# Values and output products of an attention pair in other places of a decoder layer's program order

**Profile.** One profiled execution on the slowest core, in us unless ns is written; L12 is line 12 of the kernel. 1 busy time (PEld: TensorE's weight loads), 2 busy tenths in 40 slices (PEclk: granted clock), 3 DMA queues, 4 the chain that ended last, 5 costly groups with the idle time before them and its releaser, 6 DMA issues.

```text
span 1480.0 us, 28555 instructions
## 1 busy us (share of the span) xinstructions
PE 1310.6 (89%) x8960; PEld 984.6 (67%) x8960; DVE 865.3 (58%) x2800; ACT 742.2 (50%) x2168; POOL 576.1 (39%) x921
## 2 busy tenths in 40 slices
PE   1898999998999989898998989899899989996765
PEld 0666767676777767676776767677676767665533
DVE  2434445657666665657666565756666575755653
ACT  2454545554645555454555545455555546463321
POOL 1434353435353533435344343534344343523200
PEclk9999999999999999999999999999999999998955
DMA  6000011010101011010101011010101101010110
GB/s 225 8 8 8 15 38 28 26 40 14 55 12 49 25 38 30 23 51 14 49 17 47 23 30 42 14 50 17 50 25 39 30 21 46 14 42 17 44 46 15
DMA packets 42151, 51.32 MB, mean 35 GB/s; under 512 B 8595, under 2 KB 29203, under 8 KB 41747
## 3 DMA queue, kind: packets, MB, share of 16 engines
q1 hardware_dynamic: 42004, 49.50, 12.0%
HBM read 19.83 MB, written 4.19 MB: 16 GB/s over the span
## 4 chain that ended last, share of the span: by engine, by line
PE 72%; DVE 12%; POOL 6%; issue 4%; ACT 2%; DMA 0%; DVEq 0%; ACTq 0%; SPq 0%; POOLq 0%
PE bank L535 18%; PE bank L510 9%; PE y_bank L585 5%; PE bank L518 5%; PE bank L677 5%; PE bank L573 4%; PE bank L562 4%; PE bank L544 4%; PE bank L554 3%; PE bank L502 3%; PE bank L552 3%; PE bank L650 2%; POOL q_inv L488 2%; POOL probs L472 2%; PE bank L609 2%
## 5 line engine op out<-in xcount | busy, mean ns | idle before, releaser
L465 POOL TENSOR_TENSOR qk_rot<-qk_rot,rope_sin 128x512 f32<-128x512 f32 x128 | 163.6, 1278 | 479.4 <-DVE rope_sin L874 477.5
L472 POOL TENSOR_SCALAR probs<-probs,row_inv 128x128 f32<-128x128 f32 (+1 forms) x512 | 214.1, 439 | 196.8 <-DVE row_inv L890 195.2
L735 ACT ACTIVATE probs<-scores,neg_max 128x128 f32<-128x128 f32 (+1 forms) x512 | 225.8, 448 | 75.0 <-DVE neg_max L882 75.0
L793 ACT ACTIVATE m_probs<-bank 128x512 f32<-128x512 f32 x256 | 139.0, 596 | 212.7 <-PE bank L665 212.7
L882 DVE CUSTOM_DVE_ANT_0 scores<-bank,mask_s 128x128 f32<-128x128 f32 (+1 forms) x512 | 152.0, 352 | 120.7 <-PE bank L554 120.7
L746 ACT ACTIVATE probs_t<-bank 128x384 f32<-128x384 f32 x256 | 114.9, 494 | 107.5 <-PE bank L562 107.1
L898 DVE TENSOR_REDUCE m_max<-bank 128x2 f32<-128x512 f32 x256 | 164.1, 682 | 5.2 <-PE bank L650 5.0
L562 PE MATMUL bank<-ident,probs 128*128 128x128 f32 x768 | 113.5, 278 | 43.6 <-POOL probs L472 43.6
L535 PE MATMUL bank<-wqkv_high,x_t_high 128*128 128x512 f32 x384 | 140.6, 448 | 4.7 <-DVE h_rows L916 3.2
L488 POOL TENSOR_TENSOR q_inv<-q_ss,power 128x4 f32<-128x4 f32 x128 | 126.8, 1010 | 38.3 <-DVE q_ss L988 38.3
L585 PE MATMUL y_bank<-wout_s,o_t 128*128 128x256 f32 x512 | 135.0, 387 | 0.0
(11 more groups left out here) (147 smaller groups left out, 2374.3 us busy)
## 6 DMA issues: line engine op xcount, KB each, us to landing
fk_parts<-fk_high SPq DMA_DIRECT2D x128, 64.0 KB, 2.1
fq_parts<-fq_high SPq DMA_DIRECT2D x128, 64.0 KB, 2.1
x_in<-in_x SPq DMA_DIRECT2D x16, 256.0 KB, 2.7
z<-in_x SPq DMA_DIRECT2D x16, 256.0 KB, 2.7
c_in<-in_ctx_in SPq DMA_DIRECT2D x16, 256.0 KB, 2.7
fk_parts<-fk_low SPq DMA_DIRECT2D x64, 64.0 KB, 2.1
fq_parts<-fq_low SPq DMA_DIRECT2D x64, 64.0 KB, 2.1
out<-z SPq DMA_DIRECT2D x16, 256.0 KB, 2.1
```

Source lines behind the costliest of these rows:

```text
L465: nc.gpsimd.tensor_tensor(tile, tile, rope_sin[n % 2][:, :], ALU.add).then_inc(rot_done, 1)
L472: ins = nc.gpsimd.tensor_scalar(tile, tile, row_inv[:, n % STAT_SLOTS, t:t + 1], 1.0, ALU.mult, ALU.mult)
L735: ins = nc.scalar.activation(probs[:, n % P_SLOTS, lo:hi], scores[:, n % S_SLOTS, lo:hi], ACT.Exp, bias=neg_max[:, at, t:t + 1], scale=-1. ...
L793: nc.scalar.activation(m_probs[:, n % MP_SLOTS, :], ring.bank("m_again", b, m)[:, :], ACT.Exp)\
```

**Old kernel.**

| | before |
|---|---|
| median of 3 runs | 1479.32 us |
| profiled execution, its own time | 1481.75 us |
| span of the profile | 1480.0 us |
| mean granted TensorE clock | 0.956 |
| PE busy (matmul) | 1310.6 us, 89% |
| PEld busy (weight load, overlaps PE) | 984.6 us, 67% |
| DVE busy | 865.3 us, 58% |
| ACT busy | 742.2 us, 50% |
| POOL busy | 576.1 us, 39% |

**Computes.**

```
x = _layernorm(x + attn(x, W_qkv, W_out))          # softmax(mask(rope(q) rope(k)^T)) v, then W_out
x = _layernorm(x + xattn(x, ctx, ctx, Wq, bq, Wk, bk, Wv, bv))
x = _layernorm(x + ffn(x, ...))
# ffn: q_scaled = (q / |q| + query_embedding) * softplus(temperature), per head of 16
#      h = softmax(q_scaled k^T / 4) v
#      gates = softmax(h Wr^T + br), top 3 kept; sw = softmax(h Ws^T + bs)
#      out = (h * sum of masked gates) Wp^T + bp
```

**Patch.** Only places in the program order change. The mask follows the scores directly. The values of a pair stand behind the scores of the next pair and the routed scores, ahead of the first projection. The output products of the same pair come late in that same tick, where before they stood in the next tick ahead of its scores. The routed values move to the next tick, just ahead of the values, and their transposes back to late in that tick.

```diff
--- before.py
+++ after.py
@@ -71,12 +71,12 @@
         for p in range(PAIRS):
             put(t + p - 1, 8.0, "pair", b, p)
             put(t + p, 2.0, "scores", b, p)
-            put(t + p, 3.0, "mask", b, p)
+            put(t + p, 2.05, "mask", b, p)
             put(t + p, 3.5, "exp", b, p)
             put(t + p, 5.0, "norm", b, p)
             put(t + p + 1, 0.0, "turn", b, p)
-            put(t + p + 1, 6.0, "values", b, p)
-            put(t + p + 2, 1.5, "y", b, p)
+            put(t + p + 1, 2.3, "values", b, p)
+            put(t + p + 1, 8.5, "y", b, p)
         put(t + 3, 9.0, "cT", b)
         put(t + 4, 9.0, "xk", b)
         put(t + 6, 9.0, "xv", b)
@@ -103,14 +103,14 @@
             put(t + 17 + 2 * i, 0.5, "stack_k", b, i)
             put(t + max(19, 17 + 2 * i), 0.5, "stack_q", b, i)
             put(t + 21 + 2 * i, 9.6, "m_turn", b, i)
-            put(t + 24 + 2 * i, 7.5, "m_values", b, i)
-            put(t + 25 + 2 * i, 0.7, "m_back", b, i)
+            put(t + 25 + 2 * i, 2.25, "m_values", b, i)
+            put(t + 25 + 2 * i, 7.5, "m_back", b, i)
         for h in range(HALVES):
             put(t + 20 + h, 2.1, "m_scores", b, h)
             put(t + 23 + h, 2.2, "m_again", b, h)
             put(t + 23 + h, 3.2, "m_exp", b, h)
             put(t + 20 + h, 3.3, "m_max", b, h)
-        put(t + 23, 2.0, "v_copy", b)
+        put(t + 23, 2.6, "v_copy", b)
         put(t + 32, 0.8, "hT", b)
         put(t + 32, 5.5, "gate", b)
         put(t + 32, 9.7, "factor", b)
```

**Estimate beforehand.** The prediction took TensorE to bound the kernel, its matmuls busy for 89% of the span, with the gain to come from its waits. It summed 1479 - 20 - 20 + 18 = 1457 us, range 1432 to 1486.

**Effect.** The kernel now needs 4.5% more time.

| | before | after |
|---|---|---|
| median | 1477.76 us (4 runs) | 1544.27 us (4 runs, 1541.5 to 1549.83) |
| ratio to before | | 1.0453 (1.0426 to 1.0481) |
| span of the profile | 1480.0 us | 1539.7 us |
| mean granted TensorE clock | 0.956 | 0.942 |

The account below looks back on a forecast made before the run.

Parts of the forecast that it names:

- Fewer switches between narrow and wide products: TensorE's weight loads before values and routed-value transposes: one narrow block per step saves about 20 of 60 us of waits.
- Earlier scores halve the waits for probabilities: Before the probability transposes: scores, masks and exponentials start about 1 us earlier, so about half of 43.6 us goes, 20 us.
- The projection falls behind the masks' wait in the crowded tick: Bank ring: the projection after the values waits for the first masked scores; up to 16 x 1.5 = 24 us, charged 18.
- their departure from between the transposes and the scores: Output products leave the stretch between probability transposes and scores, so scores, masks and exponentials start about 1 us earlier.
- The strongest slow case: Late exponentials delay probabilities some 0.6 us in each of 64 steps with routed values: 1521 us, half 1500; slower 0.22.

**Why the prediction was wrong.**

In what follows a tick is one round of the program's list, from one pair's scores to the next; 8 ticks make a batch element, and tick 2 of each element is crowded with work of VectorE.

**The main cause.** The values and the output products moved together carry the whole loss. With those two moved and the routed values left where they were, the kernel took 1546.0 us; the full change took 1544.3 and the kernel before 1477.8. The move took TensorE's own work out of stretches in which it waits for chains of fixed length on other engines, so the chains came to light:

- In tick 2 a chain on VectorE and GpSimd runs from the transpose of the routed maxima to the first norm and the masks. In the middle of the run it took 9.75 to 9.85 us in the kernel before, in the changed one and in all four that put a part back. Before, the output products (0.96 us) and a projection (1.66 us) lay in it; after, the values (0.87 us) alone. TensorE's longest stop grew from 2.93 to 6.08 us, and all its idle time inside the chain from 4.65 to 6.36 us. With the scaling of the queries moved behind the masks, so that the chain takes 6.46 us, the two moves cost 37 us (1491.7 against 1454.5) instead of 68 (1546.0 against 1478.0, the kernel before in the same round). So 31 of the 68 us hang on the length of this chain. The crowded tick does not stop losing with it: with the short chain the two moves still lengthen it from 11.37 to 14.10 us, with a stop of 2.41 instead of 1.07 us and half the clock behind it.
- Ticks 0 and 4 lose 0.9 and 0.8 us with the long chain and with the short one (10.44 to 11.31 and 9.22 to 9.99 us with the long), an estimate of 26 us over the 16 elements. This fits waits for banks at the start of a tick, which the output products had covered: the routed scores waited 1.46 us instead of 0.60 in tick 0 and 0.36 us instead of nothing in tick 4. Putting the output products back alone took the wait in tick 0 to 0.26 us and that in tick 4 away.

The routed values' move then costs nothing with the long chain (1544.3 against 1546.0 us) and 24 us with the short one (1515.8 against 1491.7). By the median lengths of the ticks, it adds some 2.6 us to ticks 3 to 7 in both cases, though only 1.2 us of work came in on balance: with the long chain, ticks 3, 5 and 7 took in 1.2 us of work each and grew by 1.1 to 1.3 us, and ticks 4 and 6 lost 1.2 us of work each and gave back 0.6 and 0.3 us. With the long chain ticks 0 to 2 give back 2.9 us, 1.7 of them in tick 2, where the routed values had run at half clock behind the stop; with the short one they give back 1.6 us.

**Point by point.**

- *Fewer switches between narrow and wide products give 20 us.* The stops of the loads went as forecast before the transposes (26.0 to 0.2 us) and partly before the values (34.2 to 24.3 us), but the time is not found at that size. Ticks 3, 5 and 7, which do not wait, grew 0.17 us less each than the 1.22 us of work that moved in, an estimate of 8 us over 16 elements. An element in the middle of the run took 79.6 us outside TensorE's waits of more than 0.15 us, in the kernel before and in the changed one alike. Matmul busy time is the same in both (1310.6 and 1310.3 us) and does not settle it. The Trainium skill, Perfetto Trace Analysis, Identifying the Most-Contended Engine, says that matmul busy time is not a good measure of how close a kernel is to roofline. No run here tests that rule; the busy share fell from 89% to 85% as the waits grew.
- *Earlier scores halve the waits for probabilities, 20 us.* The waits did halve, 43.6 to 23.1 us, but this step brought no time. In the kernel before 23.7 us of them lay inside the chain of the crowded tick, whose length did not change; what was saved there came back in the stop at its end. The output products, now ahead of the transposes, also hide a late normalisation: put back alone they leave 64.1 us of such waits, and the kernel takes 1574.3 us.
- *The projection falls behind the masks' wait in the crowded tick, at most 24 us, charged 18.* This step failed. The place was right, the size and the mechanism were not: the stops of the crowded tick rose from 30.0 to 75.7 us over the run, by 45.7 us. The sum took the stop's end as given by the masks' bank and counted one projection. With the values of that one pair put back the time stayed at 1544.5 us, and the stop only moved to the transposes of the first norm. It was 0.8 us shorter there, and half the clock lasted longer behind it. What had to be counted was all that TensorE does between the chain's first and last link, its waits there too, and the output products had left it as well.
- *Missing term: what the output products covered.* This step failed too. The sum booked their departure from between the transposes and the scores as a gain of about 1 us per tick, and not as work lost behind the last wide product, whose bank the other engines had still to read. Ticks 0 and 4 lost 0.9 and 0.8 us each by it and by the move of the values.
- *The strongest slow case: late exponentials of ScalarE make TensorE wait in every second tick, 1500 to 1521 us.* The side was right, the cause in the main not: the ticks that hold the routed values after the change, 3, 5 and 7, do not wait at all in the middle of the run, and the time lies 23 us beyond the slowest that was named. With ScalarE's copies put behind the exponentials the kernel took 1557.3 us, and 1568.9 with the output products back as well (1574.3 without the late copies). In tick 4 the probabilities were held by GpSimd, which normalises behind the rotary addition of the tick's first projection. This came 7.21 us after the scores in the changed kernel with the exponentials late or early, 6.4 us with the output products back, again late or early, and 5.9 us in the kernel before, as the projection now follows the values. Only in tick 6, which has no rotary addition, did earlier exponentials take 0.4 us off, and 0.8 us with the output products back.

**Values and output products hang together.** Putting only the values back gives 1582.5 us, for the output products late in the same tick then wait 42.0 us for ScalarE's copy of the values. Either half of that move undone alone is slower than both left in place, so undoing one part does not price it.

What stays open: no kernel takes the bank waits of ticks 0 and 4 away and leaves all else, so their share is read from the lengths of ticks and not shown alone. How much of the crowded tick's loss is idle time and how much is half clock was not separated either. The 13 us that the late copies cost behind the start of the last element were not explained.

**What to carry to other kernels.**

In a list order shared by several engines, a piece's place on TensorE is worth what it covers. Time taken out of a stretch in which TensorE waits can come back only in part (here 0.9 of the 2.4 us of work that left ticks 4 and 6), and the same work is paid nearly in full in the stretch that takes it in. Before a piece is moved, look for the chain of other engines that starts just ahead of its old place, and count all TensorE work between that chain's first and last link; the stop grows by about what leaves. A wait inside such a chain is no gain when it is shortened, for it comes back at the chain's end (here 1.7 us of waits for probabilities in each element). And a shorter stop need not give time back: one was 0.8 us shorter here at the same time of the kernel, with half the clock lasting longer behind it.

**What the runs showed of the hardware.**

The granted clock falls inside the long stop and stays at half into the work behind it. The changed kernel, around the stop that lasts to 723.77 us (same columns as above; the clock is the third number from the end):

```profile
718.00:719.50 1.50, 0.00 (x0) 0.00 (x0) 0.73 (x2) 1.11 (x3) 1.50 (x3) 1.00 0.00 0
719.50:720.50 1.00, 0.00 (x0) 0.00 (x0) 0.21 (x1) 0.00 (x0) 0.75 (x1) 0.67 0.41 142
720.50:723.00 2.50, 0.00 (x0) 0.00 (x0) 2.43 (x6) 0.00 (x0) 0.00 (x0) 0.50 0.14 48
723.00:726.00 3.00, 2.23 (x5) 1.82 (x6) 2.56 (x12) 1.86 (x8) 0.17 (x1) 0.50 0.00 0
726.00:727.00 1.00, 1.00 (x6) 0.75 (x5) 0.00 (x0) 0.23 (x1) 1.00 (x4) 0.67 0.00 0
```

TensorE had been idle since about 717.7 us when the grant went from full speed (2.4 GHz) to half (1.2 GHz), and it worked at half for some 3 us after the stop. The kernel before also had a half-clock stretch behind its shorter stop of 2.93 us (0.50 from 706 to 709 us):

```profile
706.00:708.00 2.00, 2.00 (x19) 0.73 (x18) 0.27 (x2) 1.46 (x6) 1.46 (x4) 0.50 0.00 0
```

Not expected: four kernels with different waits came to the same 88.8 us per element: the changed one, the one with the values of one pair put back, and the two with late copies. With the late copies, tick 6 was 0.37 us shorter and tick 2 was 0.36 us longer than after, and full speed came back later behind the stop. In the equal window, 11 to 12 us after the scores of tick 2, the changed kernel had a grant of 0.93 and the one with the late copies 0.57 (the changed kernel first):

```profile
815.28:816.28 1.00, 1.00 (x10) 1.00 (x9) 0.00 (x0) 0.72 (x2) 0.97 (x3) 0.93 0.00 0
```

```profile
820.35:821.35 1.00, 1.00 (x7) 1.00 (x6) 0.00 (x0) 0.60 (x1) 0.97 (x3) 0.57 0.00 0
```

So in a kernel with a long stop in each round, a small saving elsewhere can be given back at half clock behind the stop.
